# A graph block on one core: leaky slope on ScalarE, masked maximum in place, one exponential, and re-ordered calls

## What was changed

ScalarE's parametric ReLU adds f_i to f_j and applies the slope, from PSUM to SBUF, for each of the four tiles. DVE then masks the tile in place; it stores mask minus e and its row minimum. ScalarE takes one exponential of the negated tile, in place, which also gives the row sum. The four small offset instructions, the second exponential and the DVE pass that joined the two are gone. PE's own instructions are the same in kind and number. The calls of all four engines are in another order, in full(i) and at both ends; iterations 4, 5, 13 and 14 are now written out on some engines.

```diff
-            def exps(i, k, c):
+            def leaky(i, k, c):
                 if on(i, GB):
                     if c == 0:
-                        act.wait_ge(nb_done, (i - (GB - 1)) * 2)
-                    if c == 2 and gru_done(i - 1):
-                        act.wait_ge(nb_done, (i - (GB - 2)) * 2)
-                    if c >= 2:
-                        act.wait_ge(prob_done, (i - GB) * C + (c - 1))
-                    act.activation(e1[:, c % 2], g[:, k % 2, c], ACT.Exp, bias=nb1[:, k % 2, c:c + 1])
-                    act.activation(e2[:, c % 2], g[:, k % 2, c], ACT.Exp, bias=nb2[:, k % 2, c:c + 1], scale=SLOPE).then_inc(exp_done, 1)
+                        act.wait_ge(fj_mm, i - (GB - 1))
+                        act.wait_ge(hp_done, i - (GB - 1))
+                    act.activation(e[:, k % 2, c], (HN if gru_done(i - 1) else G0)[:], ACT.Prelu,
+                                   bias=hp[:, (k + 3) % RING, c, D:D + 1], alpha=SLOPE).then_inc(e_done, 1)
+
+            def exps(i, k, c):
+
+                if on(i, GB):
+                    act.wait_ge(g_done, (i - GB) * C + (c + 1))
+                    act.activation(e[:, k % 2, c], e[:, k % 2, c], ACT.Exp, bias=nmax[:, k % 2, c:c + 1], scale=-1.0,
+                                   accum_out=psums[:, k % 2, c:c + 1]).then_inc(exp_done, 1)
...
-            def scores(i, k, lo=0, hi=C):
+            def scores(i, k, c):
                 if on(i, GB):
-                    dve.wait_ge(fj_mm, i - (GB - 1))
-                    for c in range(lo, hi):
-                        dve.tensor_tensor_reduce(out=g[:, k % 2, c], in0=(HN if gru_done(i - 1) else G0)[:], in1=neg_ring[:, k, c], scale=1.0,
-                                                 scalar=-3.0e38, op0=ALU.add, op1=ALU.max,
-                                                 accum_out=gmax[:, k % 2, c:c + 1]).then_inc(g_done, 1)
-            def offsets(i, k, lo=0, hi=C):
...
-            def probabilities(i, k, c):
-                if on(i, GB):
-                    dve.wait_ge(exp_done, (i - GB) * C + (c + 1))
-                    dve.scalar_tensor_tensor(out=prob[:, c], in0=e1[:, c % 2], scalar=1.0, in1=e2[:, c % 2],
-                                             op0=ALU.mult, op1=ALU.max, accum_out=psums[:, k % 2, c:c + 1]).then_inc(prob_done, 1)
+                    dve.wait_ge(e_done, (i - GB) * C + (c + 1))
+                    dve.tensor_tensor_reduce(out=e[:, k % 2, c], in0=e[:, k % 2, c], in1=neg_ring[:, k, c], scale=-1.0,
+                                             scalar=3.0e38, op0=ALU.add, op1=ALU.min,
+                                             accum_out=nmax[:, k % 2, c:c + 1]).then_inc(g_done, 1)
...
             def turn_prob(i, k, c):
                 if on(i, GB):
-                    pe.wait_ge(prob_done, (i - GB) * C + (c + 1))
+                    pe.wait_ge(exp_done, (i - GB) * C + (c + 1))
```

The end of ScalarE's program, where the last graph's softmax stands:

```diff
             attention_input(18, 2, 0, 2)
             attention_input(18, 2, 2, 4)
-            turned_prob(18, 2, 1)
+            exps(18, 2, 3)
+            turned_prob(18, 2, 2)
             values(18, 2)
-            turned_prob(18, 2, 2)
+            leaky(19, 3, 0)
+            leaky(19, 3, 1)
+            leaky(19, 3, 2)
+            leaky(19, 3, 3)
             exps(19, 3, 0)
             turned_prob(18, 2, 3)
             exps(19, 3, 1)
```

More of the change, by code:

```diff
@@ L334, in _ @@
             state_low(4, 0, 1)
-            for i in range(6, 16):
-                full(i)
+            natural_low0(5, 1)
+            scale2(5, 1)
+            centre2(5, 1)
+            normed2(5, 1)
+            norm_scale(6, 2)
+            state_low(5, 1, 1)
+            for i in range(7, 15):
+                full(i)
+            natural_low0(14, 2)
+            scale2(14, 2)
+            centre2(14, 2)
+            normed2(14, 2)
+            norm_scale(15, 3)
+            state_low(14, 2, 1)
             natural_low0(15, 3)
@@ L607, in _ @@
             normed(5, 1)
+            values(4, 0)
             candidate(4, 0, 0)
-            values(4, 0)
-            for i in range(5, 15):
+            neighbours_high(5, 1, 2)
+            leaky(5, 1, 0)
+            for i in range(5, 13):
                 full(i)
+            leaky(13, 1, 1)
+            leaky(13, 1, 2)
+            own_candidate(13, 1, 2)
+            natural_high(13, 1, 1)
+            state_high(12, 0, 1)
+            exps(13, 1, 0)
+            update_gate(13, 1, 2)
@@ new lines, in _ @@
+            leaky(13, 1, 3)
+            reset_gate(13, 1, 2)
+            neighbours_high(13, 1, 1)
+            exps(13, 1, 1)
+            exps(13, 1, 2)
+            turned_prob(13, 1, 0)
+            candidate(13, 1, 2)
+            own_candidate(13, 1, 1)
+            first_state(13, 1)
+            first_state_high(13, 1)
+            exps(13, 1, 3)
+            reset_gate(13, 1, 1)
+            update_gate(13, 1, 1)
+            neighbours_high(13, 1, 0)
+            turned_prob(13, 1, 1)
@@ new lines, in _ @@
+            turned_prob(13, 1, 2)
+            reset_gate(13, 1, 0)
+            candidate(13, 1, 1)
+            turned_prob(13, 1, 3)
+            own_candidate(13, 1, 0)
+            state_high(13, 1, 2)
+            attention_input(13, 1, 0, 4)
+            natural_high(13, 1, 2)
+            normed(14, 2)
+            update_gate(13, 1, 0)
+            candidate(13, 1, 0)
+            values(13, 1)
+            neighbours_high(14, 2, 2)
+            state_high(13, 1, 1)
+            leaky(14, 2, 0)
@@ new lines, in _ @@
+            own_candidate(14, 2, 2)
+            update_gate(14, 2, 2)
+            natural_high(14, 2, 1)
+            leaky(14, 2, 1)
+            leaky(14, 2, 2)
+            leaky(14, 2, 3)
+            exps(14, 2, 0)
+            reset_gate(14, 2, 2)
+            neighbours_high(14, 2, 1)
+            exps(14, 2, 1)
+            turned_prob(14, 2, 0)
+            candidate(14, 2, 2)
+            first_state_high(14, 2)
+            first_state(14, 2)
+            exps(14, 2, 2)
+            turned_prob(14, 2, 1)
@@ new lines, in _ @@
+            exps(14, 2, 3)
+            own_candidate(14, 2, 1)
+            turned_prob(14, 2, 2)
+            update_gate(14, 2, 1)
+            reset_gate(14, 2, 1)
+            neighbours_high(14, 2, 0)
+            turned_prob(14, 2, 3)
+            candidate(14, 2, 1)
+            own_candidate(14, 2, 0)
+            attention_input(14, 2, 0, 4)
+            state_high(14, 2, 2)
+            natural_high(14, 2, 2)
+            update_gate(14, 2, 0)
+            reset_gate(14, 2, 0)
+            values(14, 2)
@@ L646, in _ @@
             neighbours_high(16, 0, 2)
+            leaky(16, 0, 0)
+            leaky(16, 0, 1)
+            leaky(16, 0, 2)
+            leaky(16, 0, 3)
+            state_high(15, 3, 1)
+            natural_high(16, 0, 1)
             own_candidate(16, 0, 2)
-            state_high(15, 3, 1)
+            exps(16, 0, 0)
+            exps(16, 0, 1)
+            reset_gate(16, 0, 2)
+            turned_prob(16, 0, 0)
             update_gate(16, 0, 2)
-            natural_high(16, 0, 1)
-            exps(16, 0, 0)
@@ L1075, in _ @@
             neighbours_low(4, 0, 2)
+            scores(4, 0, 0)
+            scores(4, 0, 1)
             state_high(3, 3, 1)
-            scores(4, 0, 0, 4)
             natural_low(4, 0, 1)
-            offsets(4, 0, 0, 4)
+            natural_high0(4, 0)
             residual(4, 0)
+            scores(4, 0, 2)
+            scores(4, 0, 3)
             keep(4, 0, 2)
+            neighbours_low(4, 0, 1)
+            reset(4, 0, 2)
+            before_tanh(4, 0, 2)
+            adjacency(4, 0)
@@ L1082, in _ @@
             x2_stats(4, 0)
[L1083 to L1088 removed]
+            x_stats(5, 1)
+            x2_mean(4, 0)
             state_low(4, 0, 0)
[L1090 to L1091 removed]
+            mask(4, 0)
+            reset(4, 0, 1)
+            x_mean(5, 1)
+            before_tanh(4, 0, 1)
             renew(4, 0, 2)
[L1093 removed]
+            new_state(4, 0, 2)
@@ L1094, in _ @@
             neighbours_low(4, 0, 0)
-            before_tanh(4, 0, 1)
-            x_stats(5, 1)
-            new_state(4, 0, 2)
-            x_mean(5, 1)
-            probabilities(4, 0, 3)
+            renew(4, 0, 1)
             keep(4, 0, 1)
-            renew(4, 0, 1)
-            mask(4, 0)
             new_state(4, 0, 1)
-            reset(4, 0, 0)
+            adjacency(5, 1)
             output(4, 0)
             natural_low(4, 0, 2)
+            reset(4, 0, 0)
             before_tanh(4, 0, 0)
-            for i in range(5, 15):
+            state_low(4, 0, 2)
@@ L1110, in _ @@
+            for i in range(5, 13):
                 full(i)
+            keep(12, 0, 0)
+            renew(12, 0, 0)
+            new_state(12, 0, 0)
+            neighbours_low(13, 1, 2)
+            scores(13, 1, 0)
+            scores(13, 1, 1)
+            scores(13, 1, 2)
+            natural_low(13, 1, 1)
+            keep(13, 1, 2)
+            scores(13, 1, 3)
```

(215 more changed lines are left out.)

454 lines of the change are left out of this document (213 added, 241 removed).

## What the kernel has to compute

```python
h = relu(layernorm(x))
for l in range(3):                         # per graph
    aggr = A.T @ (h @ weight[l])           # A = adj != 0, 512 x 512
    h = gru_cell(aggr, h)                  # r, z: sigmoid, n: tanh
x = x + h
h = relu(layernorm(x)) @ W.T
e = f_i[:, None] + f_j[None, :]            # f_i = h @ a1, f_j = h @ a2
e = where(e >= 0, e, 0.2 * e)
att = softmax(where(adj > 0, e, -9e15), axis=2)
x = x + att @ h
```

## Baseline

| | |
|---|---|
| time, median of 3 runs | 462.88 us (462.76 to 464.03) |
| span of the profiled execution | 461.1 us |
| PE busy | 449.4 us, 97% |
| DVE busy | 423.1 us, 92% |
| ACT busy | 352.6 us, 76% |
| POOL busy | 159.3 us, 35% |
| chain that ended last | PE 91%, DVE 5%, ACT 1% |

### One profiled run, no edit

How to read it: one execution, slowest core, us unless ns; L and a number is a source line. 1 busy time by engine, 2 the same in 40 slices (tenths; PEclk the granted TensorE clock), 3 DMA queues, 4 the chain that set the end, 5 groups by cost and what they waited for, 6 DMA issues and landing times.

```text
span 461.1 us, 8208 instructions
## 1 busy us (share of the span) xinstructions
PE 449.4 (97%) x2612; PEld 382.7 (83%) x2612; DVE 423.1 (92%) x1101; ACT 352.6 (76%) x637; POOL 159.3 (35%) x165
## 2 busy tenths in 40 slices
PE   8999999999999999999999999999999999998985
PEld 7778778898888889888898988889898888887675
DVE  4988889999999999999999999999999999989986
ACT  3565767878879787887978788797978879695882
POOL 3233271262533326253332625333252623041110
PEclk9999999999999999999999999999999999999999
DMA  7320020301203030110303021020202100000001
GB/s 313 115 92 1 4 111 2 114 11 50 80 24 114 25 114 15 49 77 24 114 25 114 23 57 60 24 114 25 114 24 54 62 25 0 25 1 24 2 23 48
DMA packets 7675, 26.43 MB, mean 57 GB/s; under 512 B 848, under 2 KB 1360, under 8 KB 5584
## 3 DMA queue, kind: packets, MB, share of 16 engines
q1 hardware_dynamic: 7632, 25.90, 15.5%
HBM read 21.70 MB, written 4.19 MB: 56 GB/s over the span
## 4 chain that ended last, share of the span: by engine, by line
PE 91%; DVE 5%; ACT 1%; issue 1%; POOL 1%; DMA 1%; DVEq 0%
PE X L1261 19%; PE G L1392 10%; PE G L1377 5%; PE Z L1245 5%; PE R L1245 5%; PE R L1246 5%; PE R L1247 5%; PE Z L1247 5%; PE Z L1246 5%; PE X L1311 3%; PE G L1347 3%; PE HN L1247 2%; PE HN L1245 2%; PE HN L1246 2%; PE IN L1245 2%; PE IN L1247 2%
## 5 line engine op out<-in xcount | busy, mean ns | idle before, releaser
L1261 PE MATMUL X<-A_ring,nat_hi 128*128 128x512 f32 x192 | 76.5, 399 | 0.0
L1261 PE MATMUL X<-A_ring,nat_lo 128*128 128x512 f32 x192 | 75.2, 392 | 0.0
L278 POOL TENSOR_TENSOR hT_lo<-hT,hT_hi 128x512 fp32r<-128x512 f32 x19 | 25.1, 1321 | 116.2 <-ACT hT_hi L388 100.4
L1392 PEld LDWEIGHTS G<-hp,probT 128*128 128x128 f32 x480 | 59.0, 192 | 2.1
L1392 PE MATMUL G<-hp,probT 128*128 128x128 f32 x480 | 60.8, 275 | 0.0
L430 ACT ACTIVATE tz<-Z,bias 128x512 f32<-128x512 f32 x48 | 33.1, 691 | 28.4 <-PE Z L1247 27.1
L291 POOL TENSOR_SCALAR ve<-mv 128x4 f32<-128x4 f32 x16 | 8.8, 551 | 125.0 <-DVE mv L870 125.0
L463 ACT ACTIVATE e<-g,nb 128x512 f32<-128x512 f32 x64 | 46.1, 721 | 4.2 <-DVE nb L904 3.4
L464 ACT ACTIVATE e<-g,nb 128x512 f32<-128x512 f32 x64 | 45.5, 710 | 0.0
L911 DVE SCALAR_TENSOR_TENSOR prob<-e 128x512 f32<-128x512 f32 x64 | 42.9, 672 | 0.9 <-ACT e L464 0.7
L1261 PEld LDWEIGHTS X<-A_ring,nat_hi 128*128 128x128 f32 x192 | 36.1, 188 | 8.4 <-DVE nat_lo L796 0.8
(11 more groups left out here) (149 smaller groups left out, 1247.9 us busy)
## 6 DMA issues: line engine op xcount, KB each, us to landing
adj_raw<-in_adj SPq DMA_DIRECT2D x16, 1024.0 KB, 4.9
x_ring<-in_x SPq DMA_DIRECT2D x16, 256.0 KB, 2.7
out_x<-out_sb SPq DMA_DIRECT2D x8, 256.0 KB, 2.0
out_x<-inner_in SPq DMA_DIRECT2D x7, 256.0 KB, 2.0
inner_in<-in_inner SPq DMA_DIRECT2D x1, 384.0 KB, 6.0
outer_in<-in_outer SPq DMA_DIRECT2D x1, 325.0 KB, 5.5
out_x<-inner_in SPq DMA_DIRECT2D x4, 64.0 KB, 1.9
```

The source lines that it names most:

```text
L1261: mm = pe.matmul(X[:], part[s][:, c], A_ring[:, (k - s) % RING, c], start=(c == 0 and part is nat_hi), stop=(c == C - 1 and part is nat_lo))
L1392: mm = pe.matmul(own[:, c * D:(c + 1) * D], probT[:, c, j], hp[:, (k + 3) % RING, j, 0:D], start=(j == 0), stop=(j == C - 1))
```

## Measured

Run time went up by 3.5%.

The kernel now takes 479.81 us (median of 4 runs, 478.95 to 480.54), the kernel before 463.45 us beside it: ratio 1.035, 95% interval 1.0327 to 1.0373. The profiled execution has a span of 477.5 us (461.1 before), 16.4 us more.

The account below looks back on a forecast made before the run. The prediction took TensorE to bound the kernel, with gains only at the ends: 462.9 - 4.0 (tail) + 0.7 (slope pass and row sum) - 0.3 (re-ordered start) = 459.3 us, range 455.8 to 462.3 us.

Parts of the forecast that it names:

- the middle: Middle iterations: TensorE busy 20.00 of 20 us, so removing VectorE's joining passes, 42.9 us in all, gains nothing there.
- the sum: Whole kernel: 462.9 - 4.0 + 0.7 - 0.3 = 459.3 us, with no term for the middle iterations.
- The way named for a slower kernel: Some twelve middle iterations: ScalarE's later work makes TensorE wait 0.25 us each, tail gain halved: 464 us; chance of slower 0.08.
- The tail: From 420 to 461 us, TensorE idle 8.3 us: a softmax chain shorter by 4.0 us, with 0.7 us taken off.
- the offsets and the joining pass: Last three graphs: removing 0.66 us before the first exponential and 0.67 us behind the last gains 3 x 1.33 = 4.0 us.
- the slope pass and the row sum: ScalarE in the tail: slope pass now ahead of the maximum, row sum may slow the exponential; 0.7 us lost.
- the re-ordered start: Start of the kernel: calls in another order gain 0.3 us.

## Review

### Why the prediction was wrong

Predicted were 459.3 us (455.8 to 462.3); measured were 479.81 us.

**The main cause.** The masked maximum used to read f_j from PSUM and the mask from SBUF. The change made it read the slope pass's output, so both inputs are in SBUF. Such a pass of VectorE doesn't run beside GpSimd's passes over 128x512 elements: 20 of the 64 maxima took up to 1.81 us in place of 0.69 us, 64 x (1.013 - 0.684) = 21 us in all over the old duration. Of the 20, 16 lie in the middle, two in each of eight iterations, ahead of the low part of the neighbour sum, for which TensorE's transposes of the next input wait (10.6 us in 11 waits). With 44 of the 64 maxima reading PSUM again, and every call in its new place, the kernel took 467.3 us in place of 479.8, which is 12.5 of the 16.4 us that were lost, and a middle iteration 26.82 us in place of 28.15, which is that of the kernel before (26.83). The other way round, the old kernel with only this input moved to SBUF took 488.6 us in place of 464.3. With GpSimd's two subtractions beside the maxima cut to four elements, the changed kernel took 466.0 us.

**The step that failed.** "TensorE bounds this kernel ... and the change leaves its instructions as they are. So whatever VectorE loses in the middle of the pipeline buys nothing there." The first half held: no gain was to be had in the middle, as an iteration took 26.82 us with the maxima on PSUM and 26.83 us before. But the sum put the middle at 0 us, and that assumed that VectorE's remaining passes keep their durations. It counted what the change removes and never asked where the maximum's operands now lie and what GpSimd does at that moment. The page of the kernel before already had GpSimd's wide subtractions, and its timeline had them beside the maxima. VectorE was busy for 19.03 of 20 us, so there was little room for it to stand still. From iteration 4 to iteration 15 the changed kernel lost 19.58 - 2.10 = 17.5 us (it came to iteration 4 2.10 us late and to iteration 15 19.58 us late), for which the sum had no term.

**The way named for a slower kernel.** It was ScalarE: that its row of slope pass, exponential and copies makes TensorE wait, 464 us. ScalarE's extra work was real, a read of the accumulator of 0.20 us behind each exponential, 12.7 us in all. Taking it out left the kernel at 479.5 us, and the kernel with 44 maxima on PSUM kept all of ScalarE's work. In the changed kernel ScalarE wasn't what TensorE waited for. With the same arithmetic in the old order of calls it was, for 9.0 us of waits in a kernel of 477.0 us.

**The tail.** Predicted was a gain of 4.0 - 0.7 = 3.3 us: the offsets and the joining pass gone from the chain of three graphs, less something for the slope pass and the row sum. Measured from the start of iteration 17's sum over neighbours to the end: 461.1 - 425.04 = 36.1 us before, 477.5 - 444.41 = 33.1 us after, a gain of 3.0 us. The size came out near, but not by the terms named. Two rows of the kernel before, then three of the kernel after:

```profile
442.55 0.44 PE L1331 MATMUL Z<-ident,h2n 128*128 128x128 f32 x2 [1.73 <-DVE h2n L878]
...
444.22 1.02 PE L1355 MATMUL HN<-h2T,outer_in 128*128 128x512 f32 x2
```

```profile
462.32 1.02 PE L1494 MATMUL HN<-h2T,outer_in 128*128 128x512 f32 x2
...
463.38 2.42 ACT L465 ACTIVATE e<-HN,hp 128x512 f32<-128x512 f32 x4
...
465.68 0.73 ACT L472 ACTIVATE e<-e,nmax 128x512 f32<-128x512 f32 x1
```

In the kernel before the last graph's first exponential starts at 447.29 us. From the start of the matmul of f_j to it, it took 447.29 - 444.22 = 3.1 us before and 465.68 - 462.32 = 3.4 us after: the four slope passes, 2.42 us, more than used up the 0.66 us that the prediction took for the offsets. From that exponential to the end the gain was 13.8 - 11.8 = 2.0 us. The other 1.3 us lie ahead of that matmul, where TensorE had waited 1.73 us in the kernel before for VectorE's normalised input h2n. The removed instructions alone don't give this gain: with the same arithmetic in the old order the tail took 475.1 - 435.00 = 40.1 us, 4.1 more than before. How much is due to the new order wasn't separated. The slope pass itself cost what was said: 0.696 us, beside 0.69 us for a gate.

**The start.** The prediction had 0.3 us gained by the re-ordered start; 2.1 us were lost by iteration 4 (77.02 to 79.12 us). In that stretch too VectorE's gate passes met wide passes of GpSimd: one at 43.85 us took 1.49 us, one at 60.67 us took 1.41 us. With all of GpSimd's wide passes narrow 1.5 us of the 2.1 stayed, so most of it is something else, which wasn't tried.

**What the change is worth without the collision.** With all wide passes of GpSimd narrow it took 461.98 us, 0.27% (0.13 to 0.4%) under the kernel before. So even then the forecast of 459.3 us would have been 2.7 us too low. That kernel computes less on GpSimd, so it is a bound and no version to use.

**The rest, and what stays open.** With the maxima on PSUM 3.0 us over the kernel before remained. Two waits of TensorE, 2.5 us together, have GpSimd as the engine that stood still: its mean pass, 1.04 us long in the kernel before, took 3.13 and 3.67 us in the changed one beside VectorE's mask passes (they turn the adjacency into the mask) and gate passes, and TensorE waited for what follows it. The two iterations from 13 to 15, whose calls are now written out one by one, took 57.27 us with the maxima on PSUM and 53.61 us before; with all of GpSimd's wide passes narrow they still took 55.93 us, so some 2.3 us there look like the new order of calls and not collisions. No run changed only that order. The new arithmetic put into the old order, with its slope passes at one place, took 477.0 us with only two blocked maxima, so the order matters for it; whether a third order would do better is open.

### What to carry to other kernels

Before an operand moves from PSUM to SBUF, look at what GpSimd does beside that instruction: a VectorE pass with two SBUF inputs isn't the same instruction as one with an input in PSUM, though alone they take the same 0.69 us. What it costs depends on what waits behind it: with the maxima on PSUM other passes were still lengthened by 16 us in all, and the middle of the pipeline ran as fast as before. A count of removed instructions says nothing of those that stay: VectorE lost 196 of its 1101 instructions here and was busy for only 10 us less (412.9 against 423.1), and the kernel took 16 us more. Where a row's mean is well above its median, as 1.013 against 0.689 us here, read the timeline around its longest instances first.

### What the runs showed of the hardware

The blocking goes both ways. The timeline of the kernel after, where GpSimd is the one that stands still:

```profile
376.81 3.52 POOL L286 TENSOR_TENSOR rstd<-ve,halves 128x4 f32<-128x4 f32 x1
...
377.94 2.35 DVE L878 TENSOR_SCALAR neg_ring<-adj_raw 128x2048 bf16<-128x2048 int32 x2
378.12 3.67 POOL L277 TENSOR_TENSOR x2c<-x,mv 128x512 f32<-128x512 f32 x1
...
382.96 0.66 PE L1470 MATMUL G<-ident,h2n 128*128 128x128 f32 x4 [1.17 <-POOL h2n L293]
```

The mean pass x2c starts 0.18 us behind two mask passes of VectorE and takes 3.67 us, where it took 1.04 us in the kernel before. A mask pass reads one tensor of SBUF only, so this is another case than that of two inputs, and no run was made to separate it. A narrow GpSimd pass is held up by it too: the power of four elements a partition (rstd) took 1.01 us at its shortest, and 3.52 us here, ending with the mask passes. In the kernel before it took 2.25 us in 11 places, each with a mask pass of 1.22 us inside it, and ended just behind that. The other way round the narrow pass did no harm: in the kernel before 62 VectorE passes of 128x512 with both inputs in SBUF overlapped such a power and no wide pass, and all took 0.68 to 0.69 us.

ScalarE's groups in the kernel after, the read of the row sum and the only table load:

```profile
L472 ACT ACTIVATION_READ_ACCUMULATOR e<-e,nmax 128x1 f32 x64 | 12.7, 199 | 0.0
...
L369 ACT ACT_TABLE_LOAD x1 | 1.3, 1283 | 0.7 <-PEq L1897 0.7
```

The row sum of an exponential is an instruction of its own, 0.20 us each, and parametric ReLU, exponential and tanh alternate in this kernel with one table load in all. The Trainium skill, page "ScalarE: Activation LUTs", section "Table sets: the hidden batching unit", counts exponential and tanh to one set; the trace agrees, one load of 1.28 us.
